# Keys projected before queries, and the second group's conditioning placed between the first group's projections

### What does this kernel compute?

```python
# conditioning: 8 blocks of 4 tokens for each sequence
block_repr = inputs.reshape(B, 8, 4, H).sum(axis=2)
keys = einsum('bnh,kh->bnk', block_repr, Wk)
keys = keys / sqrt(mean(keys * keys) + EPS) * rms_weight
attn = softmax(einsum('bnh,h->bn', keys, q))
attended = einsum('bn,bnh->bh', attn, block_repr)
y = layernorm(inputs + einsum('bh,kh->bk', attended, Wo)[:, None]) * gamma + beta
# causal attention, 32 heads of 8, with a distance bias
q, k, v = split(y @ W_attn + b_attn, 3)
probs = softmax(where(causal, q @ k.T / sqrt(8) + bias, MASKED))
x = x + (probs @ v) @ W_proj + b_proj
# GRU over the 32 tokens, state from cond, then a linear layer
hs = scan(gru_cell, cond, x)
x = x + hs @ (weight * scale).T + bias
```

### Which lines change?

It puts the key projection ahead of the query projection, in the prologue and in every group of the loop. In the prologue, the conditioning of group 1 gets banks of its own (`ps_s` for the projected row, `ps_t` for the spread), and its steps stand on PE between the projections of group 0 instead of behind them; the product of group 2 goes to `ps_m` and stands ahead of the first scores, where it stood behind them in `ps_a`. The first group's transposes in the loop no longer wait for `kw_out`. The block sums of groups 1 and 2 go from DVE to POOL, the low parts of group 0's yT from POOL to DVE, the zeroing of `vbd` to the head of DVE's program (it was in part on POOL, in part on DVE), the fill of `masked` to ACT. The weights are rounded in the order k, q, v, ahead of `round_proj(0)`. Six warm products stand before the first transposes, and twelve are gone from before the first scores.

```diff
@@ -274,6 +277,9 @@
         block = ctx.enter_context(nc.Block())
 
         proj_ps = ps_a[0:MH, 0:E]
+        proj_ps_1 = ps_s[0:MH, 0:E]
+        bias_ps = ps_s[:, 512:512 + C]
+        warm_ps = ps_s[:, 512:768]
 
         def x_group(g):
             return x_tok[bass.ds(g * GT, GT), :, :].rearrange("t p e -> p t e")
...
@@ -443,24 +448,24 @@
                     nc.gpsimd.tensor_tensor(yT_r[1][:, c, :], yT[:, c, :], yT_r[0][:, c, :],
                                             ALU.subtract).then_inc(yt_lo, 1)
 
-            def block_sums(k):
-
-                pool.wait_ge(l_xf, DMA * (k - 2))
+            def block_sums(k, loaded, n):
+
+                pool.wait_ge(loaded, n)
                 pool.wait_ge(kw_mm, k)
                 for c in range(C):
                     four = xf[:, c, k, :, :].rearrange("p (n a w) b -> p n a w b", a=2, w=2)
                     nc.gpsimd.tensor_tensor(blk_pair[:, c, :, :, :], four[:, :, :, 0, :], four[:, :, :, 1, :],
                                             ALU.add).then_inc(blk_half, 1)
                 for c in range(C):
-                    pool.wait_ge(blk_half, C * (k - 3) + c + 1)
+                    pool.wait_ge(blk_half, C * (k - 1) + c + 1)
                     nc.gpsimd.tensor_tensor(blkT[:, c, :, :].rearrange("p b n -> p n b"), blk_pair[:, c, :, 0, :],
                                             blk_pair[:, c, :, 1, :], ALU.add).then_inc(blk_sum, 1)
 
             inverse_rms(0)
-            nc.gpsimd.memset(vbd[:, 0:HG, :, :, :], 0.0).then_inc(zeroed, 1)
+            block_sums(1, l_xf0[1], DMA)
             inverse_std(0)
-            rest_of_y(0)
             inverse_rms(1)
+            block_sums(2, l_xf0[2], DMA)
             inverse_std(1)
             def softmax_shift(n):
 
@@ -480,7 +485,7 @@
                     if n + 1 < NT:
                         softmax_shift(n + 1)
...
@@ -569,33 +574,38 @@
                 act.wait_ge(ot_mm, n + 1)
                 copy_out(oT[:, :, :].rearrange("p c n -> p (c n)"), ps_m[:, 0:E]).then_inc(ot_out, 1)
 
+            def round_weights(cols):
+
+                copy_out(w_qkv_r[0][:, :, cols], w_qkv[:, :, cols]).then_inc(wqkv_hi, 1)
+
             cond_out(0, ps_a[:, 0:512], first=True)
             act.wait_ge(l_small, 3 * DMA)
             copy_out(share_r[:, :], share).then_inc(share_ready, 1)
+            copy_out(masked[:, :].rearrange("p (h k) -> p h k", k=S),
+                     kst[:, K_FILL:K_FILL + S].unsqueeze(1).to_broadcast([P, NH, S])).then_inc(filled, 1)
+            act.wait_ge(l_qkv, DMA)
+            round_weights(K_COLS)
             cond_exp(0)
-            round_proj(0, first=True)
-            act.wait_ge(l_attn, 2 * DMA)
-            for m in range(3):
-                cols = slice(m * E, (m + 1) * E)
-                copy_out(w_qkv_r[0][:, :, cols], w_qkv[:, :, cols]).then_inc(wqkv_hi, 1)
+            round_weights(Q_COLS)
+            round_weights(V_COLS)
+            round_proj(0, proj_ps, first=True)
             cond_out(1, ps_m[:, :])
             normalise_tokens(0)
-            act.wait_ge(l_small, 3 * DMA)
             for c in range(C):
                 transpose_out(0, c, yT_r[0], yt_hi)
                 transpose_out(0, c, yT, yt_out)
+            cond_exp(1)
+            k_chunk(0, 0)
+            k_chunk(0, 1)
+            round_proj(1, proj_ps_1)
             act.wait_ge(w_ready, 1)
             q_chunk(0, 0)
             q_chunk(0, 1)
-            cond_exp(1)
-            k_chunk(0, 0)
-            k_chunk(0, 1)
             v_half(0, 0)
             v_half(0, 1)
-            round_proj(1)
             normalise_tokens(1)
+            cond_out(2, ps_m[:, :])
             softmax_exp(0, 0)
-            cond_out(2, ps_a[:, 0:512])
 
             def tile_step(g, i):
 
@@ -611,16 +621,16 @@
                     transpose_out(g + 1, 1, yT, yt_out)
                 probs_out(n)
                 if i == 0 and not last_group:
-                    q_chunk(g + 1, 0)
+                    k_chunk(g + 1, 0)
                 if i == 0 and g + 2 < NG:
                     cond_exp(g + 2)
                 if i == 0 and not last_group:
+                    k_chunk(g + 1, 1)
+                if i == 1 and not last_group:
+                    q_chunk(g + 1, 0)
                     q_chunk(g + 1, 1)
-                if i == 1 and not last_group:
-                    k_chunk(g + 1, 0)
-                    k_chunk(g + 1, 1)
                 if i == 1 and g + 2 < NG:
-                    round_proj(g + 2)
+                    round_proj(g + 2, proj_ps)
                 if i == 2 and not last_group:
                     v_half(g + 1, 0)
                     v_half(g + 1, 1)
@@ -682,20 +692,16 @@
 
         @block.vector
         def _(dve):
-            def block_sums(k, loaded, n, first=False):
-
-                dve.wait_ge(loaded, n)
-                if not first:
-                    dve.wait_ge(kw_mm, k)
-                for c in range(C):
-                    src = xf[:, c, bass.ds(k, 1), :, :].rearrange("p o (n w) b -> p (o n) b w", w=S // NBLK)
-                    nc.vector.tensor_reduce(blkT[:, c, :, :].rearrange("p b n -> p n b"), src,
-                                            axis=AX_X, op=ALU.add).then_inc(blk_sum, 1)
-
-            block_sums(0, l_xf0[0], DMA, first=True)
+            nc.vector.memset(vbd[:, :, :, :, :], 0.0).then_inc(vbd_zero, 1)
+            dve.wait_ge(l_xf0[0], DMA)
+            for c in range(C):
+                nc.vector.tensor_reduce(blkT[:, c, :, :].rearrange("p b n -> p n b"),
+                                        xf[:, c, 0, :, :].rearrange("p (n w) b -> p n b w", w=S // NBLK),
+                                        axis=AX_X, op=ALU.add).then_inc(blk_sum, 1)
             ones = vbd[:, HG, :, :, :].rearrange("p f b (n d) -> p (f b n) d", d=HD)
             dve.wait_ge(l_small, 3 * DMA)
             nc.vector.tensor_tensor(wqr[:, :], row[:, R_Q, :], row[:, R_RMS, :], ALU.mult).then_inc(wq_done, 1)
+            nc.vector.tensor_scalar(bq[:, :], vec[:, V_BQ:V_BQ + C], SCALE, None, ALU.mult).then_inc(w_ready, 1)
 
             def cond_sums(k):
...
@@ -829,41 +834,40 @@
 
             dve.wait_ge(wq_done, 1)
             cond_sums(0)
-            nc.vector.tensor_copy(masked[:, :].rearrange("p (h k) -> p h k", k=S), kst[:, K_FILL:K_FILL + S].unsqueeze(
-                1).to_broadcast([P, NH, S])).then_inc(filled, 1)
             cond_scores(0)
             cond_shift(0)
             cond_normalise(0)
             select_blocks(0)
-            nc.vector.memset(ones, 0.0).then_inc(filled, 1)
-            rest_of_proj(0)
-            rest_of_weights(0)
-            block_sums(1, l_xf0[1], DMA)
-            add_proj(0)
+            rest_of_proj(0, proj_ps)
+            add_proj(0, ps_a)
             token_stats(0)
             mean_and_variance(0)
-            nc.vector.tensor_scalar(bq[:, :], vec[:, V_BQ:V_BQ + C], SCALE, None, ALU.mult).then_inc(w_ready, 1)
-            rest_of_weights(1)
-            rest_of_weights(2)
-            dve.wait_ge(filled, 2)
+            rest_of_weights(1, K_COLS)
+            cond_sums(1)
+            rest_of_weights(2, Q_COLS)
+            rest_of_weights(3, V_COLS)
+            cond_scores(1)
+            dve.wait_ge(vbd_zero, 1)
             for h in range(HG):
                 slot = ones[32 * h:32 * h + 32, :, h:h + 1]
                 last = nc.vector.tensor_copy(slot, key_factor[32 * h:32 * h + 32, :].unsqueeze(1).to_broadcast(
                     [32, GT * TB * NQ, 1]))
             last.then_inc(zeroed, 1)
-            cond_sums(1)
-            cond_scores(1)
             cond_shift(1)
+            for c in range(C):
+                dve.wait_ge(yt_out, c + 1)
+                nc.vector.tensor_tensor(yT_r[1][:, c, :], yT[:, c, :], yT_r[0][:, c, :],
+                                        ALU.subtract).then_inc(yt_lo, 1)
             cond_normalise(1)
-            dve.wait_ge(bv_mm, 1)
-            nc.vector.tensor_tensor(b_out[:, :], ps_s[:, 0:C], vec[:, V_BPROJ:V_BPROJ + C],
-                                    ALU.add).then_inc(b_out_done, 1)
             select_blocks(1)
-            block_sums(2, l_xf0[2], DMA)
-            rest_of_proj(1)
-            add_proj(1)
+            rest_of_proj(1, proj_ps_1)
+            add_proj(1, ps_t)
             token_stats(1)
             mean_and_variance(1)
+            dve.wait_ge(bv_mm, 1)
+            nc.vector.tensor_tensor(b_out[:, :], bias_ps, vec[:, V_BPROJ:V_BPROJ + C],
+                                    ALU.add).then_inc(b_out_done, 1)
+            dve.wait_ge(filled, 1)
             softmax_mask(0, 0, first=True)
             softmax_max(0, 0)
...
@@ -1094,12 +1098,12 @@
                 if i == 0:
                     pe.wait_ge(yt_hi, C * k + C)
                     pe.wait_ge(yt_out, C * k + h + 1)
+                    project_qk(k, E, k_mm, h)
+                elif i == 1:
+                    pe.wait_ge(k_out, 2 * k + h + 1)
```

(82 more changed lines are left out.)

### Where does the old version spend its time?

How to read it: one execution, slowest core, us unless ns; L and a number is a source line. 1 busy time by engine, 2 the same in 40 slices (tenths; PEclk the granted TensorE clock), 3 DMA queues, 4 the chain that set the end, 5 groups by cost and what they waited for, 6 DMA issues and landing times.

```text
span 474.2 us, 13494 instructions
## 1 busy us (share of the span) xinstructions
PE 438.6 (92%) x5458; PEld 357.6 (75%) x5458; DVE 334.8 (71%) x1015; ACT 241.8 (51%) x561; POOL 106.9 (23%) x119
## 2 busy tenths in 40 slices
PE   7669799999999999999999787999999999999995
PEld 5347467768777677877878666889999998999984
DVE  3815567869888697886979874567676868676675
ACT  2243455857748567495686453444444444444432
POOL 7330234533345333352332220000000000000000
PEclk9759889999999999999999899999999999999999
DMA  8611421242413325132131200000000101010101
GB/s 304 239 44 30 113 84 31 84 120 63 152 32 90 116 66 156 28 87 69 50 89 33 82 25 1 2 1 24 24 23 24 43 3 46 0 46 8 38 24 66
DMA packets 34268, 30.36 MB, mean 64 GB/s; under 512 B 4128, under 2 KB 29344, under 8 KB 34208
## 3 DMA queue, kind: packets, MB, share of 16 engines
q1 hardware_dynamic: 34208, 29.51, 19.7%
HBM read 16.91 MB, written 8.39 MB: 53 GB/s over the span
## 4 chain that ended last, share of the span: by engine, by line
PE 79%; DVE 8%; ACT 4%; issue 3%; SPq 3%; DMA 2%; POOL 1%; DVEq 0%; ACTq 0%; POOLq 0%
PE ps_a L1070 10%; PE ps_s L1277 6%; PE ps_t L1277 6%; PE ps_o L1277 6%; PE ps_m L1161 5%; PE ps_t L1132 5%; PE ps_s L1249 5%; PE ps_s L1119 5%; PE ps_t L1249 4%; PE ps_a L1079 4%; PE ps_a L1249 4%; PE ps_m L1249 4%; PE ps_o L1143 3%; PE ps_a L1017 3%; SPq L332 2%
## 5 line engine op out<-in xcount | busy, mean ns | idle before, releaser
L469 POOL TENSOR_TENSOR sc<-masked,mx 128x512 f32<-128x512 f32 x32 | 46.3, 1446 | 124.0 <-DVE mx L797 124.0
L1070 PE MATMUL ps_a<-yT_r,w_qkv_r 128*128 128x512 f32 x192 | 51.6, 417 | 1.5 <-ACT yT_r L525 1.5
L789 DVE COPY_PREDICATED masked<-kst,ps_s 128x512 f32<-128x512 int32 x64 | 43.9, 734 | 5.6 <-issue 3.4
L1070 PEld LDWEIGHTS ps_a<-yT_r,w_qkv_r 128*128 128x128 f32 x192 | 36.2, 197 | 12.1 <-issue 3.4
L559 ACT ACTIVATE sc<-sc 128x512 f32<-128x512 f32 x64 | 37.0, 620 | 8.3 <-DVE sc L803 6.9
L797 DVE TENSOR_REDUCE mx<-masked 128x16 f32<-128x512 f32 x64 | 40.4, 671 | 0.0
L652 ACT ACTIVATE zg<-ps_t,brz 128x128 f32<-128x128 f32 x64 | 20.1, 364 | 38.7 <-PE ps_t L1277 38.7
L491 ACT ACTIVATE pT<-ps_t 128x512 f32<-128x512 f32 x64 | 35.1, 601 | 7.9 <-PE ps_t L1132 6.9
L933 DVE SCALAR_TENSOR_TENSOR rg<-ps_o,vec,rg 128x128 f32<-128x128 f32 x64 | 19.5, 345 | 27.2 <-PE ps_o L1277 23.3
L1277 PEld LDWEIGHTS ps_s<-hT,w_hh 128*128 128x128 f32 x256 | 33.1, 191 | 4.5 <-DVE hT L951 2.4
L1161 PE MATMUL ps_m<-oT,w_p 128*128 128x128 f32 x256 | 35.6, 283 | 0.8 <-ACT oT L491 0.8
(11 more groups left out here) (116 smaller groups left out, 869.8 us busy)
## 6 DMA issues: line engine op xcount, KB each, us to landing
xf<-in_x_feat SPq DMA_DIRECT2D x8, 512.0 KB, 4.6
xg<-in_x_tok SPq DMA_DIRECT2D x8, 512.0 KB, 5.4
kbd<-kn SPq DMA_DIRECT2D x128, 32.0 KB, 1.9
v_dram<-vn SPq DMA_DIRECT2D x16, 256.0 KB, 2.5
vbd<-v_dram SPq DMA_DIRECT2D x64, 64.0 KB, 2.0
out_feat<-ost SPq DMA_DIRECT2D x16, 256.0 KB, 2.0
w_qkv<-in_wqkv SPq DMA_DIRECT2D x1, 768.0 KB, 7.3
w_ih<-in_wih SPq DMA_DIRECT2D x1, 768.0 KB, 10.1
```

The costliest lines, as they stand in the source:

```text
L469: nc.gpsimd.tensor_tensor(shifted, kept, m.unsqueeze(2).to_broadcast([P, NH // 2, S]), ALU.subtract).then_inc(sc_sub[1], 1)
L789: nc.vector.copy_predicated(kept, keep.unsqueeze(1).to_broadcast([P, NH // 2, S]), ps_s[:, h * 512:(h + 1) * 512].rearrange("p (h k) -> p ...
L1070: last = nc.tensor.matmul(bank, w_qkv_r[a][:, c, first_col + m * P:first_col + (m + 1) * P], yT_r[b][:, c, :], start=(a == b == c == 0), s ...
```

### How fast was the old version?

| | |
|---|---|
| time, median of 3 runs (lowest to highest) | 474.86 us (474.80 to 476.51) |
| profiled execution: its own time, its span | 476.0 us, 474.2 us |
| mean granted TensorE clock | 0.969 |
| busy share of PE, weight load, DVE, ACT, POOL | 92%, 75%, 71%, 51%, 23% |
| chain that ended last | PE 79%, DVE 8%, ACT 4%, issue 3%, queue 3%, DMA 2%, POOL 1% |

### Faster or slower?

New time over old: 0.9837, so faster.

The changed kernel takes 468.46 us (466.65 to 469.77, 4 runs), beside 475.24 us for the kernel before in the same comparison: a ratio of 0.9837, 95% interval 0.9805 to 0.9869, or 7.7 us less (0.0163 x 475.24; the interval is 6.2 to 9.3 us). The ratio was not formed from these two medians, which stand 6.8 us apart. The forecast was 463.6 us, 11.3 us less than 474.86, and a range of 460.0 to 468.0. On the base of the forecast the result is 467.1 us (0.9837 x 474.86), inside the range by 0.9 us; the median of the new runs as it stands, 468.46 us, is 0.46 us above its upper end. The profiled execution took 468.63 us, with a span of 466.8 us and a mean granted clock of 0.98.

The account below looks back on a forecast made before the run. The prologue, about 63 us, was bound by one chain of dependent steps over all engines, loop and GRU by TensorE. Terms 1.9 + 1.5 + 5.2 + 1.2 - 1.9 + 3.8 - 0.4 = 11.3 us gave 463.6 us, between 460.0 and 468.0.

Parts of the forecast that it names:

- the gain of the prologue is the gain of the kernel: Loop and GRU: bound by TensorE with the same work, so the prologue's gain, 11.3 us, was taken as the kernel's.
- The twelve warm products gone, the steps of group 1 set between projections, group 2's product ahead of the first scores: Prologue, up to the first scores: 5.2 us and about 1.2 us less, against 1.9 us back for group 2's product.
- Block sums of group 1 off DVE: Prologue, ahead of the first add: group 1's block sums leave DVE, 1.9 us less.
- From the first scores to the loop's first projection: Way into the loop, 11.3 us: transposes no longer wait for the kw_sb copy, tile 0's softmax still runs; 3.8 us less.
- The fill at the head of DVE: Start of DVE: a fill of 5120 columns ends some 0.4 us after the first input has landed, a 0.4 us loss.
- The clock that was to come back: First projections, at half clock before: block product and six warm products in front recover 1.5 us of at most 2.5.
- The strongest rival: Loop: `kn` not yet copied out, TensorE stalls 2.5 us in each of seven groups, about 481 us; chance of slower 0.02.

### Why was the prediction right, and where its sum was too large?

**The cause of the gain.** The time fell because, in the prologue, TensorE reached the first scores 4.5 us earlier (they ended at 47.16 instead of 51.69 us) and the loop's first projection 7.9 us earlier (55.09 instead of 63.03). The runs divide these 7.9 us. Without the twelve warm products alone, the kernel before reached that projection 2.3 us earlier (60.67 beside 62.96 us on PE's timeline) and took 3.2 us less. The changed kernel with its queries first again reached it 5.7 us earlier (57.27), so the rest of the change, the second group's conditioning between the projections with its own banks and the wait for the copy of `kw_sb` gone, carries some 3.4 us. Keys first carries the last 2.25 us (57.27 to 55.02): with queries first the key loads were issued at 41.53 instead of 36.66 us, and TensorE waited 1.87 us for them. The division takes the parts in this order and rests on one trace of each kernel; the middle part is a difference, and was not run alone. Some 0.8 us more came at the end of the loop, also from keys first (below).

**The reasoning that the gain of the prologue is the gain of the kernel**, since loop and GRU are bound by TensorE with the same work, held up to the last group of the loop. The loop takes 30.0 us from one block product to the next before and after, with the granted clock at 1.00 from 70 to 230 us in both traces, and the lead at its first block product (6.4 us) was 6.5 us at its last (205.72 to 199.19 us). But at the GRU's first product it was 7.3 us (290.39 to 283.09), and it stayed there: the spans differ by 7.4. In the last group of the kernel before, the chain ran through the DMA queue: 16 key loads, issued from 252.49 to 264.28 us, and the values behind them, for which TensorE stood idle for 0.99 us at 271.12 us. With keys first the key loads began at 239.31 us, some 7 us earlier even when the lead is taken off, and this wait was gone. With the queries projected first again TensorE waited 0.35 us there, and 85.2 us passed from the last block product to the GRU instead of 84.1; where the rest of that went was not followed. The sum had no term for this.

**The twelve warm products gone, the steps of group 1 set between projections, group 2's product ahead of the first scores**: forecast as 5.2 + 1.2 - 1.9 = 4.5 us. From the end of the first 12 projection matmuls to the end of the first scores passed 15.93 us before and 11.31 after: 4.6 us. Right.

**Block sums of group 1 off DVE**: forecast 1.9 us. From the low part of the projected row to the first add of y passed 2.66 us before and 0.70 us after: 2.0 us. Right.

**From the first scores to the loop's first projection**: forecast 3.8 us less, measured 11.34 to 7.93, 3.4 us less. Nearly right. What ended last there was DVE: TensorE waited until 54.7 us for `cs`, a step of the next group's conditioning, behind the scaling of `w_f` (1.45 us) and the mask of tile 1; `cs` itself took 0.74 us.

**The fill at the head of DVE: the term that was mis-sized.** It was put at 0.4 us and had cost 2.8 us in the trace by the end of the first block product. Its length was guessed well (4.33 us for 5120 columns), but it started at 1.87 us, not at 0.73, and so put the first block sums off by 1.15 us. And the sum stopped at that delay: it did not ask what TensorE would do meanwhile. It sat idle from 5.6 to 8.1 us, its granted clock was 0.58 from 8 to 12 us (half is 1.2 GHz, full 2.4), and the block product took 3.59 instead of 1.97 us. With the fill in pieces on POOL the product took 1.96 us, the first scores came at 43.32 instead of 45.96 us, and the kernel took 466.3 us. With the fill left alone and TensorE kept busy by five more warm products the product also took 1.96 us. In another execution with the changed kernel's own head it took 1.95 us. So of the 2.8 us the 1.15 us stood in every trace with the fill there, and the 1.6 us in some.

**The clock that was to come back: the second mis-sized term.** The forecast took 1.5 us off the first projections for the work now standing in front of them. They took 5.10 instead of 5.55 us: 0.45 us. The block product and the six warm products did run warm (20.2 to 24.5 us), but TensorE then waited until 26.8 us for y and worked in small pieces up to 30.8; the clock was at 0.56 from 30 to 36 us, as in the kernel before. Warm products help where they reach up to the work that is to be warm. With the fill moved to POOL in one piece, a DVE stall delayed the chain, so that the warm products ran up to 29.7 us and the transposes of y followed at once; then the twelve matmuls took 3.5 us (32.59 to 36.06), with the clock at 1.00.

```profile
30.00:36.00 6.00, 5.25 (x14) 3.92 (x14) 2.40 (x7) 2.29 (x5) 0.00 (x0) 0.56 0.00 0
```

(The changed kernel: stretch, sum and count of PE, PEld, DVE, ACT, POOL, then the clock, the DMA share and GB/s.) The Trainium skill, page "TensorE: Matmul & The Clock Gate", section "What's actually happening", says that throttled is the default state and activity releases it. This trace agrees on the second half: the granted clock was 1.00 from 21 to 23 us, with TensorE busy throughout, and 0.50 from 31 to 33, after TensorE had worked only 2.6 of the 5 us from 25 to 30.

**A term that was left out.** The loop's first projection ran warm before (2.99 us) and took 4.54 us after, 1.55 us more. Having drawn everything forward, the change left TensorE with the softmax of tile 0 uncovered, 1.60 us of work from 50 to 55 us:

```profile
50.00:55.00 5.00, 1.60 (x10) 0.92 (x10) 4.97 (x14) 4.37 (x8) 3.34 (x4) 1.00 0.47 132
```

With 2.3 us of warm products set into that gap the projection took 3.16 us.

So at the end of that projection the kernel led by 6.4 us, where the sum had 11.3: 2.4 us are the fill, 1.05 the first clock term, 0.4 the way into the loop, 1.55 the second fall of the clock, and -0.5 small gains that were not in the sum. With the 0.8 us at the end of the loop the two traces come to 7.4 us. The timed gain is 7.7 us by the ratio and 6.8 by the medians; the executions of the changed kernel differ by up to 3 us, so this agrees as far as the times can tell. The gain is about a third less than the sum. That the result still stands inside the range owes something to luck: without the 0.8 us at the end of the loop, which nothing in the forecast foresaw, it would be at 467.9 us, just under the upper end of 468.0.

**The strongest rival**, that keys projected one tile earlier would find `kn` not yet copied out and stall the loop, did not happen: the step of 30.0 us in the loop did not get longer. Of the loop only its first projection did (1.55 us, the clock).

### What carries over to other kernels?

A delay at the head of a chain has to be followed into the engine that waits: here 1.15 us of lateness opened a gap behind which TensorE's clock was halved for the next product, another 1.6 us. Before a fill or a copy is moved to an "idle" engine, look at what the other engine does in that stretch: here a fill on POOL stopped a DVE step for its whole length. Warm products that stand in front of a wait often cover a real wait; taking them away pays in full only when the wait's cause goes too (here 5.2 us of warm products gave 3.2 us when taken away alone). A queue that works in a fixed order can also decide the time far from where one looks: here the key loads of the last group were in the chain, and projecting the keys earlier took them off it.

### What did the runs show of the hardware?

- **A fill on POOL can stop a DVE step for its whole length.** A tensor-scalar step of 128 x 48 from SBUF took 0.26 us in the changed kernel and 4.61 us when POOL worked on block sums as it began and went on to a fill of 4.36 us; it ended 0.04 us behind the fill. The Trainium skill, page "SBUF — State Buffer", section "Who interferes with whom", says that GpSimd and some DVE instructions share a port pair as an exclusive lock, in which one of the two fully blocks. The trace agrees: no slowing, a full stop. DVE did not get in between POOL's two instructions, although its step is shown as begun 0.2 us before the fill. In the kernel before, the same step took 0.45 us and also ended 0.04 us behind a POOL fill (15.11 us).
- **Not every pair collides.** POOL's fill of `kbd` took 6.93 us beside DVE's fill of `vbd` (1.9 to 6.2 us) and 6.93 us without it, and the DVE reduction of the block sums took 1.93 us beside POOL's fill and 1.93 us with POOL idle. The step `cs` (a product of two tiles of 128 x 1 in SBUF) took 0.16 us beside POOL's fill of `vbd` in the kernel before, and 0.68 us beside POOL's block sums in the changed one.
- **The clock after a gap differs between executions.** With the fill at DVE's head the first block product took 3.58 us in one trace (idle 2.44 us before it) and 1.95 us in another (1.62 us). In the trace with queries first, with the same head, it took 3.63 us (2.31 us). In the one with 1.95 us the warm products had ended later, at 6.4 us instead of 5.6, the operands arriving at 8.06 us in both.
